# A gated delta rule stage: the head-pair turns as straight code, and another order of work on four engines

**Profiler page.** One profiled execution on the slowest core, in us unless ns is written; L12 is line 12 of the kernel. 1 busy time (PEld: TensorE's weight loads), 2 busy tenths in 40 slices (PEclk: granted clock), 3 DMA queues, 4 the chain that ended last, 5 costly groups with the idle time before them and its releaser, 6 DMA issues. The chain is left out here.

```text
span 2955.5 us, 35218 instructions
## 1 busy us (share of the span) xinstructions
PE 2610.0 (88%) x11992; PEld 1890.8 (64%) x11996; DVE 1847.1 (62%) x3199; ACT 1259.5 (43%) x1792; POOL 1108.1 (37%) x790
## 2 busy tenths in 40 slices
PE   7978999998987779999489999999999999979946
PEld 4746777877776345555357777777777777744723
DVE  3736665556641144444368888888888888732767
ACT  3522222222211012222137777777777777742522
POOL 0011111011100034444238777777667776750002
PEclk8879999999976889999789999999999999978878
DMA  1011000000000279999620000000010000004000
GB/s 54 0 61 43 15 29 30 29 15 30 29 15 0 72 217 266 270 266 268 178 79 19 26 26 30 28 26 26 26 33 26 29 26 25 12 8 177 0 7 15
DMA packets 87673, 186.79 MB, mean 63 GB/s; under 512 B 12964, under 2 KB 32548, under 8 KB 87025
## 3 DMA queue, kind: packets, MB, share of 16 engines
q1 hardware_dynamic: 72864, 158.47, 17.0%
q0 software_dynamic: 14672, 26.50, 4.3%
HBM read 171.82 MB, written 21.50 MB: 65 GB/s over the span
## 5 line engine op out<-in xcount | busy, mean ns | idle before, releaser
L2600 DVE TENSOR_TENSOR lh_lo<-lh_e,lh_hi 128x1024 fp32r<-128x1024 f32 x256 | 445.7, 1741 | 40.3 <-ACT lh_e L2393 40.3
L2506 POOL TENSOR_TENSOR lh_acc<-lh_acc,lh_e 128x512 f32<-128x512 f32 x240 | 364.2, 1517 | 281.4 <-ACT lh_e L2393 272.1
L2509 POOL TENSOR_TENSOR lh_acc<-lh_acc,lh_e 128x512 f32<-128x512 f32 x240 | 375.6, 1565 | 18.8
L2581 DVE TENSOR_REDUCE lh_nmx<-psum 128x1 f32<-128x512 f32 x512 | 333.5, 679 | 75.5 <-PE psum L2203 75.3
L2390 ACT ACTIVATE lh_hi<-psum 128x1024 fp32r<-128x1024 f32 x256 | 262.6, 1026 | 255.6 <-PE psum L2221 255.5
L2384 ACT COPY psum<-lh_mrow 128x1024 f32<-128x1024 f32 x256 | 262.0, 1024 | 5.9
L2393 ACT ACTIVATE lh_e<-psum 128x1024 f32<-128x1024 f32 x256 | 261.1, 1020 | 3.7 <-POOL lh_acc L2509 3.7
L2232 PE MATMUL psum<-lh_hi,la_kv_hl 128*128 128x512 f32 x512 | 243.6, 476 | 0.5 <-ACT lh_cxT L2399 0.5
L702 PE MATMUL psum<-g_xT,dn_w 128*128 128x512 f32 x384 | 200.1, 650 | 21.0 <-DVE dn_A L1251 14.2
L1605 PE MATMUL psum<-moe_gu,moe_xgT 128*128 128x384 f32 x512 | 183.7, 502 | 32.7 <-issue 17.2
L2219 PE MATMUL psum<-lh_qh,la_kvT_hi 128*128 128x512 f32 x512 | 202.5, 396 | 0.0
(11 more groups left out here) (378 smaller groups left out, 5221.9 us busy)
## 6 DMA issues: line engine op xcount, KB each, us to landing
moe_gu<-in_L_ffn_gate_up SPq DMA_DIRECT2D x64, 768.0 KB, 5.8
moe_wd<-in_L_ffn_w_down SPq DMA_DIRECT2D x64, 384.0 KB, 8.4
dn_w<-in_L_attn_W_heads SPq DMA_DIRECT2D x16, 1024.0 KB, 5.4
lh_r<-in_L_xattn_Wq SPq DMA_DIRECT2D x16, 512.0 KB, 3.5
lh_r<-in_L_xattn_Wo SPq DMA_DIRECT2D x16, 512.0 KB, 3.4
lh_r<-in_L_xattn_w_kc_q SPq DMA_DIRECT2D x16, 384.0 KB, 3.2
in_raw_all<-in_ctx SPq DMA_DIRECT2D x16, 256.0 KB, 4.5
ffnw_up<-in_L_ffn_up SPq DMA_DIRECT2D x1, 4096.0 KB, 21.6
```

Source lines behind the costliest of these rows:

```text
L2506: nc.gpsimd.tensor_tensor(a, a, e[n % 2][:, 0, :], ALU.add).then_inc(S["summing"], 1)
L2509: nc.gpsimd.tensor_tensor(a, a, e[n % 2][:, 1, :], ALU.add).then_inc(S["summed"], 1)
L2581: V.tensor_reduce(nmx[:, t, c:c + 1], src[:, :], AX.X, ALU.max, negate=True).then_inc(S["max_done"], 1)
L2600: V.tensor_tensor(lo[n % 2][:, :, :], e[n % 2][:, :, :], hi[n % 2][:, :, :].bitcast(F32), ALU.subtract).then_inc(S["lo_ready"], 1)
```

**Old kernel.**

| What | Value |
|---|---|
| Time, median of 3 | 2949.06 us |
| The profiled execution: time, span | 2957.51 us, 2955.5 us |
| Granted TensorE clock, mean of the span | 0.916 |
| Busy over the span: PE, DVE, ACT, POOL | 88%, 62%, 43%, 37% |
| PE busy in 210 to 850 us, where the turns run | 593.0 us (0.93 of the stretch) |
| 128x512 projection matmul (L702): median, longest | 592 ns, 1223 ns |
| 64-column matmul of the inverse (L804, L823), mean | 281 ns |
| DVE, one tap of the convolution (L1151), mean | 742 to 748 ns |
| DVE, the key products of one of four tiles (L1251), mean | 343 ns |
| POOL waits for the square sums (dn_ss) | 416.8 us, 16 times |

**Task.**

```python
def _L0_attn_ref(hidden_states, W_qkv, W_z, W_b, W_a, conv_w, A_log, dt_bias, norm_w, W_out):
    mixed = hidden_states @ W_qkv
    z = (hidden_states @ W_z).reshape(b, s, HV, DV)
    beta = jax.nn.sigmoid(hidden_states @ W_b)
    g = -jnp.exp(A_log) * jax.nn.softplus(hidden_states @ W_a + dt_bias)
    ...
    qkv = jax.nn.silu(x).transpose(0, 2, 1)
    q = _l2norm(qkv[..., :KEY_DIM].reshape(b, s, HK, DK)) * DK ** (-0.5)
    k = _l2norm(qkv[..., KEY_DIM:2 * KEY_DIM].reshape(b, s, HK, DK))
    v = qkv[..., 2 * KEY_DIM:].reshape(b, s, HV, DV)

    def step(St, inp):
        qt, kt, vt, bt, gt = inp
        St = St * jnp.exp(gt)[..., None, None]
        pred = jnp.einsum('bhk,bhkv->bhv', kt, St)
        delta = (vt - pred) * bt[..., None]
        St = St + jnp.einsum('bhk,bhv->bhkv', kt, delta)
        ot = jnp.einsum('bhk,bhkv->bhv', qt, St)
        return (St, ot)
    ...
    core = core * jax.lax.rsqrt(jnp.mean(core * core, axis=-1, keepdims=True) + EPS)
    core = core * norm_w * jax.nn.silu(z)
    return core.reshape(b, s, VALUE_DIM) @ W_out
```

**Patch.** The ten turns are generated one after the other with no loop. In the lists: the key projection of head 0 does three of its four chunks ahead of `k_features(1)`; `square_sums(0)` and `square_sums(1)` move ahead of `corner(3)` and `v_tokens(1)`; `v_tokens(0)` moves behind the last chunks of the next key projection. On ACT the copy of Y comes ahead of the tanh of k, the square of q ahead of `copy_x(1)` and the tanh of v behind it, and the second decay comes ahead of `copy_x(2)`. On DVE all four taps for k follow the key products of the head before; the SiLU of q, the second exponent, `add_epsilon(0)` and `key_products(0)` come earlier. The instructions of a turn are the same ones as before.

```diff
@@ -559,13 +559,11 @@
 
         def pipeline(eng, turn):
 
-            turn(0, None, None, 0)
-            turn(1, 0, None, 1)
-            with eng.Fori(1, H // 4) as r:
-                turn(2 * r, 2 * r - 1, 2 * r - 2, 0)
-                turn(2 * r + 1, 2 * r, 2 * r - 1, 1)
-            turn(None, H // 2 - 1, H // 2 - 2, 0)
-            turn(None, None, H // 2 - 1, 1)
+            def pair(n):
+                return n if 0 <= n < H // 2 else None
+
+            for n in range(H // 2 + 2):
+                turn(pair(n), pair(n - 1), pair(n - 2), n % 2)
 
         def tile(j, t):
             return j * NT + t
@@ -881,9 +879,9 @@
                     transposes(6, lambda t: core[:, t, :], "coreT_ps", T2)
 
 
-                project("k", 0, range(0, 2))
+                project("k", 0, range(0, 3))
                 k_features(1)
-                project("k", 0, range(2, 4))
+                project("k", 0, range(3, 4))
                 keys_keys(1)
                 keys_queries(1)
                 project("q", 0, range(0, 2))
@@ -905,13 +903,13 @@
                 turn_y(1)
                 project_z(0, 3)
                 joined(2)
+                square_sums(0)
                 corner(3)
                 turn_y(2)
-                square_sums(0)
                 project("k", 1, range(0, 2))
                 joined(3)
+                project("k", 1, range(2, 4))
                 v_tokens(0)
-                project("k", 1, range(2, 4))
                 turn_core()
                 k_features(0)
                 corner(4)
@@ -938,8 +936,8 @@
                 project_z(1, 2)
                 project_z(1, 3)
                 outputs()
+                square_sums(1)
                 v_tokens(1)
-                square_sums(1)
 
             pe.wait_ge(S["cums_out"], 2)
             pipeline(pe, turn)
@@ -1030,18 +1028,18 @@
                     nc.scalar.copy(hs[p][:, :, :].rearrange("p h n -> p (h n)"),
                                    heads[:, bass.ds(fronts * (2 * NS), 2 * NS)]).then_inc(S["hs_ready"], 1)
                 from_bank_3(khT, 1, "khT_ps", "khT_ready")
+                from_bank_3(Y, 1, "y1_ps", "y1_ready")
                 tanh("k", 0)
-                from_bank_3(Y, 1, "y1_ps", "y1_ready")
                 tanh("q", 0)
                 copy_x(0)
                 square("k", 0)
+                square("q", 0)
+                copy_x(1)
                 tanh("v", 0)
-                copy_x(1)
-                square("q", 0)
                 decay(e1, 1, 0)
                 z_tanh(0)
+                decay(e2, 2, 0)
                 copy_x(2)
-                decay(e2, 2, 0)
                 if norm is not None:
                     wait(act, "coreT_ps", norm)
                     nc.scalar.copy(coreT[:, :, :, :].rearrange("p h t n -> p (h t n)")
@@ -1282,16 +1280,16 @@
                     wait(dve, "hs_ready", fronts)
                 unit_keys(1)
                 beta_values(1)
-                conv("k", 0, (0, 1))
                 key_products(1)
                 pairs_inverse(1)
                 query_products(1)
-                conv("k", 0, (2, 3))
+                conv("k", 0, (0, 1, 2, 3))
                 conv("q", 0, (0, 1))
                 mask_corner(0)
                 conv("q", 0, (2, 3))
                 join(0)
                 silu("k", 0)
+                silu("q", 0)
                 if norm is not None:
 
                     wait(dve, "o_ready", norm)
@@ -1308,7 +1306,7 @@
                 join(1)
                 conv("v", 0, (2, 3))
                 exponent(e1, low, ALU.min, "e1_arg", 0)
-                silu("q", 0)
+                exponent(e2, up, ALU.max, "e2_arg", 0)
                 mask_corner(2)
                 if norm is not None:
                     wait(dve, "f_pow", norm)
@@ -1320,18 +1318,17 @@
                                                       in1=zs[p][:, t, :], op0=ALU.mult, op1=ALU.mult)
                     last.then_inc(S["core_ready"], 1)
                 join(2)
-                exponent(e2, up, ALU.max, "e2_arg", 0)
                 z_silu(0)
+                add_epsilon(0)
                 mask_corner(3)
-                add_epsilon(0)
                 silu("v", 0)
                 join(3)
                 unit_keys(0)
                 beta_values(0)
                 mask_corner(4)
                 conv("k", 1, (0, 1))
+                key_products(0)
                 join(4)
-                key_products(0)
                 pairs_inverse(0)
                 mask_corner(5)
                 conv("k", 1, (2, 3))
```

**Effect.** Faster: a run takes 1.4% less time than it did.

The changed kernel took 2909.69 us (median of 4 runs, 2908.72 to 2913.36); the kernel before, run beside it, 2951.59 us (2947.32 to 2958.24). The ratio is 0.9858, 95% interval 0.9836 to 0.9881: 41.9 us faster.

A forecast was written before the change was run, and what follows sets the result against it. PE (TensorE) was taken to bound the kernel, busy about 0.93 of 210 to 850 us. Waits and loop give 35 us, less 7 us of new and 5 us of unseen waits: net 23 us, so 2926 us, range 2908 to 2944.

The forecast's parts named there:

- The work in the busy share stays the same, so the gain can only come from idle time and from the clock: TensorE (PE), 210 to 850 us: busy about 0.93 of the time with unchanged work, leaving only idle time and clock.
- The loop, 9 us: PE at the turn loop: issue waits of 6.2 us plus 3.2 us for unit keys; straight code returns about 9 us.
- The key products, 10 us: PE waiting for DVE's key products: computing them earlier for both heads removes about 10 of 14.2 us.
- Unit keys, v tokens, copy of Y and the fourth corner, 16 us: PE waits: unit keys about 5 us, v tokens 3 of 4.1, copy of Y 3 of 3.4, fourth corner 5 of 5.5.
- New waits, 12 us set against the gain: Transposed-key copy (0.4 us per turn) and joined(0) (0.5 us): 7 us over eight turns, plus 5 us for unseen waits.
- The clock, a doubt with no term of its own: PE clock falls behind the inverse's narrow matmuls in most turns; eight one-column sums join them; no size in the sum.
- The strongest way to slower: Clock falls in spared turns, longer in others (about 6 us each); DVE delays PE: 2966 us; 0.04 for over 0.5% slower.

**Why the prediction was right in its direction and short in its size.**

The forecast was 2926 us, 2908 to 2944, with 23 us net from a smaller idle time of TensorE. The kernel took 2909.7 us against 2951.6 before: 41.9 us faster, ratio 0.9858 (0.9836 to 0.9881). That is inside the range, 1.7 us above its lower end. The gain is 18.9 us larger than forecast. Idle time up to the last projection fell by 30.4 us, 7.4 more than the net sum; the other 11.5 us are outside it, and the traces put them mostly to time at the lower clock.

**The main cause.** It is the new order of work on the engines, not the missing loop: with the loop put back and the new order kept, the kernel took 2914.0 us, 35.8 us less than before; with the loop taken out alone it took 2951.3 against 2949.8 us. The order did two things. It took waits from TensorE: its idle time between the first and the last projection fell from 43.5 us to 18.0 with the loop kept, and to 13.1 without it. And the new place of the eight one-column matmuls per head that sum the squares kept the clock from taking that back. With these put back behind the transposes and the v tokens (and one small VectorE step that follows them put back too), all else new, the kernel took 2947.4 us: nearly the whole gain was gone, though idle time was 19.3 us. The same 3629 matmul records ran longer, 595.9 us against 571.9 in the changed kernel, at a mean clock of 0.91 of 2.4 GHz against 0.95: some 107 us at 1.2 GHz against 62, worth 22 of these 24 us.

**The work in the busy share stays the same, so the gain can only come from idle time and from the clock.** Right but for a small part. The matmul records are 3629 before and after. Between the first and the last projection idle time fell from 43.5 to 13.1 us (30.4 us) and busy time from 584.1 to 571.9 us (12.2 us). Some 8 us of the latter are the clock (77 us at 1.2 GHz before, 62 after). The rest, 4 to 5 us, has no place in the prediction: matmuls behind a wait show longer records, and there are fewer waits.

**The loop, 9 us.** Mis-sized, and one of its three gaps misread. The gaps of 2.77 and 3.46 us for issue were the loop's and went with it. The third, a wait of 3.17 us for the unit keys behind the last pass, was not: it is 3.17 us with the loop alone taken out, and 3.06 us in the changed kernel. In that turn no next head is left whose projection could fill it. And as the two gaps went, waits came out from under them: with the loop alone taken out, that for the unit keys rose from 5.6 to 9.8 us, and idle time up to the last projection fell by 0.8 us only. Alone, the loop gave nothing; on top of the new order it gave 4.3 us.

**The key products, 10 us.** The wait is right, its worth is not. It fell from 14.2 to 2.8 us. With the old order of the key products put back it was 13.6 us again, and the kernel took 2908.9 us, no more than with the wait gone. In five middle turns idle time rose by 1.6 us each and busy time fell by 1.1 us, since the clock fell for less long. Up to the last projection that kernel was 4.6 us longer in its trace, not 11; in the kernel's time this is lost in the spread of its runs (2905.6 to 2917.5 us).

**Unit keys, v tokens, copy of Y and the fourth corner, 16 us.** The fourth corner is a group of 64-column matmuls in the fourth level of the inverse. In the stretch up to the last projection, the waits fell from 5.6 to 2.9, 3.8 to 0, 3.4 to 0 and 5.5 to 0 us: 15.4 us of idle time, in sum as sized, with less from the unit keys (2.7 us of the 5 predicted) and a little more from the other three. The sums of head 0 do fill the gap ahead of the fourth corner, as predicted, but that is not why they help: one place earlier still, with the 5.5 us of waits back in full, the kernel took 2911.7 us.

**New waits, 12 us set against the gain.** Mis-sized. The waits for the copy of the transposed keys stayed at 0.7 us, and no wait for the mask of the first level (the delay feared from four taps for k) was seen; only the copy of X (1.1 us more) and an exponent (1.3 us more) grew, up to the last projection. So this term was some 10 us too large; the loop and the unit keys, which brought less than forecast, took part of that back.

**The clock, a doubt with no term of its own.** This is the step that missed most. The prediction gave the clock nothing in the sum, and named the eight one-column sums among the narrow matmuls only as a danger. In their new places they shorten the falls: with both heads' sums in the old places five middle turns have 10, 10, 13, 17 and 13 us at the lower clock, in the changed kernel 6 us each, and the kernel takes 37.7 us less. Against the kernel before (0, 14, 14, 18 and 0 us) the clock is worth some 8 us up to the last projection. The strongest way to slower that was named, falls in every turn, did come true, but each of them was less than half as long as the three before.

**What to carry to other kernels.**

Where TensorE is busy for nine tenths of a stage and its clock wavers, cut the trace into turns and read three numbers for each: idle time, busy time and granted clock. A removed wait is worth its length only if busy time doesn't answer it; here waits of 11 us put back lengthened the stage by less than half of that, and a move of a few one-column matmuls that changed idle time by 6 us was worth 38 us. Before a wait is priced, see which other wait ends just behind it, and whether a gap put down to a loop is still there in a kernel without one, and after a change compare busy time at equal counts of instructions before any cause is named.

**What the runs showed of the hardware.**

The clock fell with TensorE busy throughout. In the changed kernel each turn has a run of 128x128 transposes, 64-column and one-column matmuls, and the windows over it show PE busy for 2.00 of 2.00 us both before and in the fall:

```profile
359.00:361.00 2.00, 2.00 (x21) 2.00 (x20) 1.54 (x6) 1.53 (x4) 0.00 (x0) 1.00 0.42 101
361.00:363.00 2.00, 2.00 (x19) 2.00 (x20) 1.08 (x3) 0.00 (x0) 0.39 (x1) 1.00 1.05 409
363.00:365.00 2.00, 2.00 (x12) 2.00 (x12) 0.00 (x0) 0.00 (x0) 1.25 (x1) 0.51 0.07 23
365.00:367.00 2.00, 2.00 (x10) 1.93 (x10) 1.29 (x2) 0.17 (x1) 0.00 (x0) 0.50 0.00 0
```

The matmul records per 2 us go from 21 and 19 to 12 and 10. The Trainium skill, page "TensorE: Matmul & The Clock Gate", section "HAM oscillation — how this bites in real kernels", ties such repeated falls to times in which TensorE waits for a DMA. The trace here differs: the last idle time of PE ahead of this fall was 0.30 us, some 4 us earlier, and the kernel with both sums put back, with 24 us less idle time than the kernel before, ran at a mean clock of 0.91 against 0.94.

Whether a turn falls depends on more than its own list of instructions: with head 0's sums put back, turns of equal lists and equal idle time (2.2 us) took 76.3 or 81.2 us. The same page, section "What's actually happening", says that the number of matmuls that run at the lower clock at the start of a kernel differs between runs of it. The runs here show such a difference for whole executions: 19 runs of the kernel before took 2937.01 to 2962.89 us, at a mean granted clock of 0.923 in the shortest and 0.915 in the longest. The changed kernel, with one short fall in every turn, kept within 2908.72 and 2913.36 us over 4 runs.

A loop's back edge cost PE 2.77 and 3.46 us of waiting for issue. The Trainium skill, page "Runtime: NRT & Kernel Launch", section "Instruction fetch mechanics", says that a taken branch to code that is not at hand stops the engine until it is fetched; the gaps agree with that, and no such gap is seen where the turns are written out. No run tested the fetch by itself.

What stays open: why the falls are shorter with the sums in their new places, the size of each sum's part (head 1's were never put back alone), and which of the other moves brings the rest beyond the 14.3 us that the sums gave in the kernel before. A rival for the cause of a fall that no run tests is the load of the next weights: in each turn the DMA queues are busy twice for about 4 us, and every fall up to the last projection begins within such a burst or up to 3 us behind it (above, 409 GB/s in 361 to 363 us). A burst is not enough by itself, as others pass at full clock, so in the kernel before that of 588 to 592 us.
